# One block of column-tile matmuls per body instead of two, with VectorE making the first tiles' arguments

**Profile.** How to read it: one execution, slowest core, us unless ns; L and a number is a source line. 1 busy time by engine, 2 the same in 40 slices (tenths; PEclk the granted TensorE clock), 3 DMA queues, 4 the chain that set the end, 5 groups by cost and what they waited for, 6 DMA issues and landing times.

```text
span 2546.3 us, 105619 instructions
## 1 busy us (share of the span) xinstructions
PE 2491.9 (98%) x35456; PEld 2042.7 (80%) x35456; DVE 2045.9 (80%) x2451; ACT 1786.1 (70%) x4223; POOL 2101.8 (83%) x1729
## 2 busy tenths in 40 slices
PE   4999999999999999999999999999999999999899
PEld 3788888888888888888888888888888888888599
DVE  6788888888888888888888888888888888888720
ACT  2777777777777777777777777777777777777522
POOL 7889898988898898989898898989898889888100
PEclk8999999999999999999999999999999999999999
DMA  4422222222222222222222222222222222223395
GB/s 136 124 62 60 62 53 67 54 61 59 61 60 59 61 59 63 52 68 54 60 60 61 60 58 61 58 64 52 67 54 60 60 61 61 58 62 99 68 231 108
DMA packets 420895, 178.20 MB, mean 70 GB/s; under 512 B 343152, under 2 KB 419952, under 8 KB 420080
## 3 DMA queue, kind: packets, MB, share of 16 engines
q1 hardware_dynamic: 420848, 177.55, 30.5%
HBM read 96.59 MB, written 80.77 MB: 70 GB/s over the span
## 4 chain that ended last, share of the span: by engine, by line
PE 95%; DVE 2%; POOL 1%; ACT 1%; SPq 1%; DMA 0%; issue 0%; DVEq 0%; POOLq 0%
PE psM L447 23%; PE psA L369 20%; PE psS L387 18%; PE psZ L418 13%; PE psB L401 6%; PE psZ L439 4%; PE psZ L423 3%; PE psM L439 3%; PE psM L473 2%; PE psA L473 1%; PE psS L458 1%; PE psA L488 1%; ACT E L602 0%; SPq L314 0%; POOL arg L730 0%; DMA arg<-z_dram 0%
## 5 line engine op out<-in xcount | busy, mean ns | idle before, releaser
L602 ACT ACTIVATE E<-psA 128x400 f32<-128x400 f32 x2560 | 1171.4, 516 | 376.4 <-PE psA L369 375.9
L880 DVE TENSOR_TENSOR E<-E,psB 128x2000 f32<-128x2000 f32 x512 | 1119.6, 2228 | 104.1 <-PE psB L401 102.1
L447 PE MATMUL psM<-cw_sb,y0T 124*128 124x200 f32 (+1 forms) x3328 | 741.3, 343 | 0.0
L369 PE MATMUL psA<-q_st,a_diag 128*128 128x200 bf16 x5120 | 689.1, 253 | 9.9 <-ACT E L602 7.5
L369 PEld LDWEIGHTS psA<-q_st,a_diag 128*128 128x128 bf16 x5120 | 495.1, 120 | 155.7 <-issue 84.3
L447 PEld LDWEIGHTS psM<-cw_sb,y0T 124*128 124x128 f32 (+1 forms) x3328 | 532.7, 191 | 14.1
L387 PE MATMUL psS<-E,ones_f 128*32 128x200 f32 x10240 | 484.2, 334 | 0.8 <-ACT E L602 0.8
L760 POOL TENSOR_TENSOR arg<-arg,s 128x1600 f32<-128x1600 f32 x124 | 452.0, 3645 | 9.7
L758 POOL TENSOR_TENSOR arg<-arg,rec 128x1600 f32<-128x1600 f32 x124 | 357.2, 2881 | 70.2 <-DVE rec L837 70.2
L418 PE MATMUL psZ<-E,v_st 128*32 128x200 f32 x8192 | 393.5, 333 | 0.0
L387 PEld LDWEIGHTS psS<-E,ones_f 128*32 128x32 f32 x10240 | 308.3, 110 | 101.2 <-ACT E L602 1.0
(11 more groups left out here) (56 smaller groups left out, 2474.9 us busy)
## 6 DMA issues: line engine op xcount, KB each, us to landing
q_st<-q_parts SPq DMA_DIRECT2D x256, 200.0 KB, 3.6
a_diag<-a_parts SPq DMA_DIRECT2D x2048, 3.8 KB
q_parts<-q_out SPq DMA_DIRECT2D x128, 250.0 KB, 2.0
E<-z_dram SPq DMA_DIRECT2D x64, 250.0 KB, 9.7
q_parts<-q_out SPq DMA_DIRECT2D x128, 100.0 KB, 2.0
z_dram<-zS SPq DMA_DIRECT2D x512, 25.0 KB, 1.5
out<-ks SPq DMA_DIRECT2D x512, 0.8 KB
z_dram<-zS SPq DMA_DIRECT2D x512, 12.5 KB, 1.4
```

The source lines that it names most:

```text
L369: mm = nc.tensor.matmul(psA[:, bank, j * G:(j + 1) * G], a_diag[:, s, u, :, fa], q_st[:, s, u, :], start=True, stop=True)
L447: mm = nc.tensor.matmul(psM[:, 0:J], y0T[0:n, c, :], cw0_sb[0:n, c, :], start=i == 0, stop=i == NCH0 - 1)
L602: nc.scalar.activation(E[:, e, c // 2, (c % 2) * 2 * G:(c % 2 + 1) * 2 * G], psA[:, ARG_BANK[c], 0:2 * G], ACT.Exp).then_inc(exp_done, 1)
L880: v.tensor_tensor(x, x, psB[:, :, p * G:(p + 1) * G].unsqueeze(1).to_broadcast((P, FA, 2, G)), ALU.mult).then_inc(norm_done, 1)
```

**Starting point.**

| what | value |
|---|---|
| median of three runs | 2548.01 us |
| the profiled execution, its own time | 2548.07 us |
| its span | 2546.3 us |
| TensorE matmul (PE), busy | 2491.9 us (98%) |
| TensorE weight loads (PEld) | 2042.7 us (80%) |
| GpSimd (POOL) | 2101.8 us (83%) |
| VectorE (DVE) | 2045.9 us (80%) |
| ScalarE (ACT) | 1786.1 us (70%) |
| chain that ended last | PE 95%, DVE 2%, POOL 1%, ACT 1% |

**Reference program.**

```python
x0_wk, x0_wv, xi_wq = inputs * wk, inputs * wv, res * wq
phi   = einsum('bfk,bgk->bkfg', x0_wk, xi_wq)
alpha = softmax(phi, axis=2)                      # over f (40)
x     = alpha * transpose(x0_wv, (0, 2, 1))[:, :, :, None]
out   = einsum('bkc,cj->bjk', x.reshape(B, K, -1), cw[0])
# layer 0: g = 40, res = inputs;  layer 1: g = 200, res = out of layer 0
# result: sum over k of both layers' outs
```

**Change tried.** In `body` of TensorE the second half's block goes, and the first half begins with everything that runs on column tiles; chunks 7, 8 and 9 of the half before now stand ahead of it. The chunks that stood before the blocks follow later:

```diff
-                    chunks(0, 1, 2)
                     if h == 0:
+                        if live(t - 2) and not past(t - 1):
+                            ksum(t - 2, 0, s, e)
+                        if live(t + 2):
+                            l0_ksum(t + 2, t - 1)
                         if live(t - 1):
+                            sums(t - 1, 0, (e + 2) % 4)
                             sums(t - 1, 1, (e + 3) % 4)
                         if live(t - 2):
                             ksum(t - 2, 1, s, (e + 1) % 4)
-                        chunks(3, 4, 5)
+                        chunks(0, 1, 2)
                         if live(T):
                             l0_transpose(T, 0)
                             l0_transpose(T, 1)
+                        chunks(3)
                         if live(t - 1):
                             spread(t - 1, 0)
...
-                        chunks(6)
+                        chunks(4)
                         if live(T):
                             l0_transpose(T, 2)
-                        chunks(7)
+                        chunks(5)
                         if live(T):
                             l0_transpose(T, 3)
                         if live(T):
                             l0_product(T, 0, 2)
-                        chunks(8)
-                        if live(T):
-                            l0_product(T, 2, 4)
-                        chunks(9)
+                        chunks(6, 7)
+                        product(2, 4)
+                        chunks(8, 9)
...
                     else:
-                        if live(t + 2):
-                            l0_ksum(t + 2, t)
-                        if live(t):
-                            sums(t, 0, (e + 3) % 4)
+                        chunks(0, 1)
+                        product(5, 7)
+                        if live(t - 1):
+                            spread(t - 1, 1)
+                        chunks(2)
                         if ends(t):
-                            spread(t - 1, 1)
                             ksum(t - 1, 0, 1 - s, (e + 1) % 4)
                             first_rounds(1)
-                        elif live(t - 1):
-                            ksum(t - 1, 0, 1 - s, (e + 1) % 4)
-                            spread(t - 1, 1)
-                        chunks(3, 4, 5)
-                        if live(T):
-                            l0_product(T, 5, 7)
-                        chunks(6)
-                        if live(T):
-                            l0_product(T, 7, 9)
+                        chunks(3, 4)
+                        product(7, 9)
+                        chunks(5, 6)
```

```diff
                     if h == (0 if exp_first(t) else 1) and live(t + 4):
                         exp0(t + 4, s)
-                    chunks(0, 1, 2)
                     if h == 0:
                         if live(t + 2):
                             q_cast(t + 2, s, 0)
                         if live(t - 2) and not past(t):
                             z_copy(t - 2, s)
-                        chunks(3, 4)
+                    chunks(0, 1, 2)
+                    if h == 0:
                         if live(T):
                             chunk_copy(T, 0)
                             chunk_copy(T, 1)
-                        chunks(5)
+                        chunks(3)
                         if live(T):
                             chunk_copy(T, 2)
+                        chunks(4, 5)
+                        if live(T):
+                            chunk_copy(T, 3)
                         chunks(6, 7)
-                        if live(T):
-                            chunk_copy(T, 3)
```

For the bodies before tile 0 the layer-0 arguments are made by VectorE (a new `args0` there, with the two operations of GpSimd's) in place of GpSimd, except in the last of those bodies:

```diff
 def exp_first(t):
-    return starts(t) and t != -2
+    return starts(t) and t != -1
...
+                if exp_first(t) and t < -3 and live(t + 5):
+                    args0(t + 5, 1 - s)
...
+                if exp_first(t) and t >= -3:
+                    q_product(t + 3)
+                    args0(t + 5, 1 - s)
```

More of the change, by code:

```diff
@@ L53, in exp_first, with drains @@
 def exp_first(t):
-    return starts(t) and t != -2
+    return starts(t) and t != -1
 def past(t):
     return isinstance(t, int) and t >= TILES
+def drains(t):
+    return isinstance(t, int) and t + 3 >= TILES
 def pos(n):
@@ L382, in sums @@
                     pe.wait_ge(part_step, 4 * t)
-                if h == 0 and not live(t + 2):
+                if h == 0 and not live(t + 3):
                     pe.wait_ge(ks_copied, TILES)
@@ L512, in chunks, with product @@
                                 arg_chunk(n, c, h, s)
+                    def product(c0, c1):
+                        if live(T):
+                            l0_product(T, c0, c1)
                     def last_chunks():
@@ L670, in body @@
                             chunk_copy(T, 1)
-                        chunks(5)
+                        chunks(3)
                         if live(T):
                             chunk_copy(T, 2)
-                        chunks(6, 7)
+                        chunks(4, 5)
                         if live(T):
                             chunk_copy(T, 3)
+                        chunks(6, 7)
                         if s == 1 and live(t + 3):
@@ L768, in body @@
                     build_v(t, s)
-                if starts(t) and live(t + 5):
-                    args0(t + 5, 1 - s)
                 if live(t + 2):
@@ L780, in body @@
                     a_rows(t + 4, 1)
-                if live(t + 5) and not starts(t):
+                if starts(t) and not exp_first(t):
+                    pool.wait_ge(y0_done, t + 5)
+                if live(t + 5) and not exp_first(t):
                     args0(t + 5, 1 - s)
@@ L844, in weight0, with args0 @@
                 v.tensor_tensor(a3, a3, s0[:, s, 2].unsqueeze(1).to_broadcast((P, F, F)), ALU.mult).then_inc(y0_done, 1)
+            def args0(T, s):
+                dve.wait_ge(small0, T + 1)
+                if pos(T - 1):
+                    dve.wait_ge(misc_done, MISC * (T - 2) + 4)
+                a3 = arg0[:, s].rearrange("p (g f) -> p g f", f=F)
+                v.tensor_tensor(a3, s0[:, s, 0].unsqueeze(2).to_broadcast((P, F, F)),
+                                s0[:, s, 1].unsqueeze(1).to_broadcast((P, F, F)), ALU.mult).then_inc(prod0, 1)
+                dve.wait_ge(prod0, T + 1)
+                dve.wait_ge(max_step, 2 * T + 2)
+                v.tensor_tensor(a3, a3, m0[:].unsqueeze(2).to_broadcast((P, F, F)), ALU.subtract).then_inc(arg0_done, 1)
             def q_product(T):
@@ L897, in body @@
                     reciprocal(t - 1)
-                if live(t + 1):
-                    ks_copy(t + 1)
+                if live(t + 2):
+                    ks_copy(t + 2)
                 if live(t - 2) and past(t):
@@ L918, in body @@
                     normalise(t - 1, 1, 1, 2 * (1 - s) + 1)
-                if live(t + 3):
+                if live(t + 3) and not exp_first(t):
                     q_product(t + 3)
```

**Forecast.** TensorE bounded the loop before; after merging, ScalarE's 13.59 us of work plus 5.2 us idle made 18.8 us, taken as 18.9 us a body, 0.45 us more. Over about 125 bodies that gave 56 us, about 2604 us, between 2500 and 2680 us.

**After the run.** New time over old: 1.2443, so slower.

The changed kernel takes 3171.2 us (median of 4 runs, 3166.08 to 3175.11) against 2548.2 us: the ratio is 1.2443, 95% interval 1.2425 to 1.2462. It is 623 us slower, far outside the range of 2500 to 2680 us. Measured over ten bodies of the loop by the starts of VectorE's large reciprocal, a body takes 23.50 us ((1252.70 - 1017.72) / 10), longer and shorter ones in turn, and before 18.44 us ((1186.94 - 1002.57) / 10).

The account below looks back on a forecast made before the run.

Parts of the forecast that it names:

- TensorE bounds the loop before: In the loop of the kernel before, TensorE is busy through all 18.44 us of a body, while ScalarE works 13.59 us.
- each passage out of the column tiles costs 0.32 us: Behind each block the next weight load stands 0.32 us, waiting only for issue; the change removes one such passage.
- TensorE's own order became 0.3 us shorter: With one passage fewer, a loop body of TensorE alone was estimated at 18.1 us, 0.3 us less.
- What the change adds is a stretch in which ScalarE gets no arguments: Blocks of 3.53 and 3.62 us become one of about 6.8 us, with the same three chunks in psA's banks before it.
- ScalarE stands still about 5 us in the block: Only about 1.8 us of ScalarE's work was thought to fit into the merged block of 6.8 us.
- the body grows by 0.45 us: The loop body was forecast at 18.9 us, 0.45 us more; over about 125 bodies that is 56 us.
- The sum: For a loop body, ScalarE's 13.59 us of work and 5.2 us idle make 18.8 us, more than TensorE needs.
- the 1.8 us assumed: ScalarE's work inside the merged block: the last exponentials, the copy of the layer-0 output and two casts, about 1.8 us.
- 0.3 us come back from overlapping exponentials: The four exponentials in 1.73 us overlap, so some 0.3 us of the body could come back.
- The layer-0 exponential, now without a block to hide it, makes TensorE wait for a bank: Ahead of the second half's chunks stands this 1.53 us exponential; TensorE should wait there for a free bank.
- The first tiles and the last bodies change by less than 10 us: Outside the steady loop, the kernel's start and end were taken as within 10 us of the kernel before.
- Direction and range: For the whole kernel: 2604 us, between 2500 and 2680 us; faster 0.34, within 0.2% 0.05, slower 0.61.

**Why the prediction was wrong.**

The main cause, 447 of the 623 us: the change moved VectorE's copy of the layer-0 sums, ks, one body earlier, and left the store that empties its buffer where it was. The kernel has one ks buffer. Before, the copy in a body needed a store of the body before; now it needs a store of its own body, which SyncE issues only behind 7.35 us of issues for the weights of the arguments and behind the load of q. VectorE waited 196.4 us for it in 43 bodies, 4.6 us a body. Behind the copy stand normalise on VectorE, then the second spread and the chunks on TensorE (a gap of 3.6 us a body in the mean, up to 5.2 us), ScalarE's casts, GpSimd's differences and the write of q, which is ahead of that store in the queue: a ring of 23.5 us instead of a body of 18.44 us. Three runs show it from both sides. With a second ks buffer alone the changed kernel took 2723.9 us instead of 3171.2, with the store put at the head of the queue 2727.5 us, and the kernel before with nothing but its store one body later took 3236.3 us. Of the other 176 us, 154 came back when half of each exponential was left out as well: ScalarE gets no arguments in the long block, and TensorE then waits for ScalarE.

Step by step:

- *TensorE bounds the loop before, and each passage out of the column tiles costs 0.32 us.* This held: the kernel before has two such gaps of 0.32 us in a body, the merged order one, ahead of the chunks. The Trainium skill says in "TensorEngine Tiling (Array Packing)", Key Properties, that a change of tiling mode drains TensorE; the trace agrees, with 0.32 us after the block in both kernels in which TensorE waited for nothing else that the profile shows. That TensorE's own order became 0.3 us shorter is only a remainder: with two ks buffers and half of each exponential left out, a body of 18.59 us still held 0.36 us of waits for ScalarE and 0.27 us for normalise (14.7 us in some 54 bodies), which leaves 17.96 us; the kernel before, less 0.18 us of wait for the reciprocals' parts (9.7 us in 54 bodies), had 18.26 us. No run has it by itself.
- *What the change adds is a stretch in which ScalarE gets no arguments.* This was the step that failed: as the list of what the change adds it was incomplete, and put any new wait through a buffer at nothing without a reason. It followed chunks, banks and exponentials, and did not ask of every other instruction that changed bodies which buffer it overwrites and who empties it. In VectorE's program `ks_copy(t + 1)` became `ks_copy(t + 2)`, and the program of the transfers was not in the diff at all. The wait that came of it cost 447 us: with a second ks buffer alone the time went from 3171.2 to 2723.9 us.
- *ScalarE stands still about 5 us in the block, so that the body grows by 0.45 us.* The mechanism is there, but this term was mis-sized as well. With the ks wait removed by a second buffer the body grew by 1.38 us (19.82 against 18.44), 176 us in all. The sum took 5.2 us of idle time for a body; ScalarE's waits there were 6.4 us a body (321.0 us in some 50 bodies), against 4.8 us before (260.7 us in some 54). In one block of 6.99 us ScalarE had 1.16 us of work, not the 1.8 us assumed, and it waited 2.10 us ahead of the cast of q and 3.99 us ahead of the copy of z. The estimate let 0.3 us come back from overlapping exponentials, and mis-sized what TensorE loses when three banks refill at ScalarE's pace: its weight loads for the chunks waited 1.6 us a body for exponentials. With half of each exponential left out as well, 154 of the 176 us came back.
- *The layer-0 exponential, now without a block to hide it, makes TensorE wait for a bank.* It did, by 0.83 us in a body near 1500 us of the kernel with two ks buffers, and cutting it to 40 of 1600 columns gave 55 us in the changed kernel with two ks buffers and nothing (ratio 1.0001) in the kernel before. It is one part of ScalarE's load, not the whole.
- *The first tiles and the last bodies change by less than 10 us.* The first exponential of layer 1 starts at 61.5 us instead of 64.3 us, so VectorE's making of the first arguments, with the rest of the new start, is worth 2.8 us there. From the start of VectorE's last large reciprocal to the end of the span the changed kernel took 133.4 us (3170.2 - 3036.85), the kernel before 130.4 us (2546.3 - 2415.93). So this held, and the loss lies in the loop.
- *Direction and range.* Slower was held likeliest, and slower it was, but only 176 of the 623 us came by the way that was named. Even with the ks wait gone, 2724 us lies beyond the 2680 us at which the range ended; the ring, for which the sum had no term, added the other 447 us.

The last 22 us (2569.8 us with two ks buffers and half exponentials, against 2548) were not taken apart further; waits for ScalarE and for normalise are still in that trace.

**What to carry to other kernels.**

When a diff moves an instruction to another iteration, read the wait beside it: which buffer does it overwrite, who releases it, and in which iteration does that release stand now? The releasing program may be one that the diff doesn't touch, and an operation of 0.2 us with one buffer can hold an in-order engine for 6 us. Merging two blocks through which a second engine gets no input saves a passage and lengthens that engine's wait. Here three banks did not bridge a block of 7 us: the gap of 0.32 us that was saved stood against 1.6 us a body of TensorE's waits for ScalarE. Before such a merge, count how long the buffers between the two engines last.

**What the hardware showed that was not expected.**

The queue of transfers is a resource with a length: 16 small loads of 3.8 KB took 7.35 us to issue, about 0.46 us each, while the 16 engines that move the data had a mean busy share of 0.21 in the loop. The store of 0.8 KB was late for want of a turn and not of bandwidth: its data had been ready for 20 us. The Trainium skill says in "DMA: Bandwidth & Descriptors", section "Issuing engines are not separate DMA queues", that the time to initiate a transfer is usually small relative to the transfer itself. For one transfer the trace is not far from that, with 0.46 us of issue against medians of 1.4 to 3.6 us from issue to landing of the other transfers of the loop; but 16 issues in a row, 7.35 us, are longer than any of these landings, and it is their sum that a store behind them waits for.

The gaps on TensorE, 3.6 us a body in the mean, also cost clock. Behind the one of 5.09 us the granted clock had a mean of 0.62 in the next 3.7 us, and it was 0.93 or 0.94 in each of the windows of 60 to 400 us that cover the loop from 180 to 3000 us; with the wait gone it was 0.993 over the span.
